# Attention 0: the values of both units of a tile multiplied together, with three buffers of turned probabilities

## The edit

The values of the two units of a tile are multiplied in one group of twice the length, in every second step and after the last one; the steps between have no values. The first unit's turned probabilities must therefore be kept a step longer: `probT` has three buffers, two alternate for the even units and the third holds the odd ones. Number, shape and data of the matmuls, transposes, copies and reductions are the same.

```diff
--- before.py
+++ after.py
@@ -707,6 +707,7 @@
     QUAD = KT // 2
     BANK0_DVE = set(range(XFILLS + 1, UNITS, 2))
     QUAD_DMAS = JH0 * 4
+    PROBS = TT + 1
 
     COPY_STEP = {f + 1: f for f in range(XFILLS)}
     for t in range(KT - 1):
@@ -727,11 +728,16 @@
         k_stack = sb("k_stack", [P, 2, NKV0, S], F32R)
         v0 = sb("v0", [P, 2, TT, KV0])
         prob = sb("prob", [P, 2, JH0, S])
-        probT = sb("probT", [P, 2, TT, JH0, P])
+        probT = sb("probT", [P, PROBS, TT, JH0, P])
         negmax = sb("negmax", [P, 2, JH0])
         sums = sb("sums", [P, 2, TT, JH0])
         recip_head = sb("recip_head", [P, 2, TT, JH0])
         recip = sb("recip", [P, 2, TT, JH0, HD0])
+
+        def probs_of(n):
+
+            return PROBS - 1 if n % TT else n // TT % (PROBS - 1)
+
         recipT = sb("recipT", [P, S])
         oT = sb("oT", [P, KT, S])
         psS = es.enter_context(nc.psum_tensor("a_psS", [P, 4, HALF_N], F32))
@@ -967,24 +973,23 @@
                                                    prob[:, n % 2, j, kt * P:(kt + 1) * P], ident[:, :])
                     last.then_inc(psT_full[kt], 1)
 
-            def values(b, u, n):
-                t, qb = n // TT, n % TT
-                if qb == 0:
-                    pe.wait_ge(o_ready, KT * b + t + 1)
+            def values(b, u, t):
+
+                pe.wait_ge(o_ready, KT * b + t + 1)
                 for kt in range(TT):
-                    pe.wait_ge(psT_copied[kt], UNITS * b + n + 2)
-                for kt in range(TT):
-                    for j in range(JH0):
-                        head = (t // REP0) * JH0 + j
-                        nc.tensor.matmul(psO[j * HD0:(j + 1) * HD0, 0, qb * P:(qb + 1) * P],
-                                         v0[:, u, kt, head * HD0:(head + 1) * HD0], probT[:, n % 2, kt, j, :],
-                                         start=(kt == 0), stop=(kt == TT - 1))
-                if qb == TT - 1:
-                    pe.wait_ge(recip_ready, KT * b + t + 1)
-                    for s in range(TT):
-                        last = nc.tensor.transpose(psO[:, 1, s * P:(s + 1) * P],
-                                                   recip[:, t % 2, s, :, :].rearrange("p j c -> p (j c)"), ident[:, :])
-                    last.then_inc(psO_full, 1)
+                    pe.wait_ge(psT_copied[kt], UNITS * b + TT * t + TT + 1)
+                for qb in range(TT):
+                    for kt in range(TT):
+                        for j in range(JH0):
+                            head = (t // REP0) * JH0 + j
+                            nc.tensor.matmul(psO[j * HD0:(j + 1) * HD0, 0, qb * P:(qb + 1) * P],
+                                             v0[:, u, kt, head * HD0:(head + 1) * HD0],
+                                             probT[:, probs_of(TT * t + qb), kt, j, :], start=(kt == 0), stop=(kt == TT - 1))
+                pe.wait_ge(recip_ready, KT * b + t + 1)
+                for s in range(TT):
+                    last = nc.tensor.transpose(psO[:, 1, s * P:(s + 1) * P],
+                                               recip[:, t % 2, s, :, :].rearrange("p j c -> p (j c)"), ident[:, :])
+                last.then_inc(psO_full, 1)
 
             for f in range(XFILLS):
                 transposed_x(0, 0, f, True)
@@ -1022,14 +1027,14 @@
                             scores(b, i, u, n + 2)
                         elif more:
                             scores(b + 1, i + u, 1 - u, n + 2 - UNITS)
-                        if n:
-                            values(b, u, n - 1)
+                        if n and n % TT == 0:
+                            values(b, u, n // TT - 1)
                         if more:
                             query_step(b + 1, 1 - u, n)
                         else:
                             for quarter, kt in update_steps.get(n, ()):
                                 update_part(quarter, kt)
-                    values(b, u, UNITS - 1)
+                    values(b, u, KT - 1)
 
             with pe.Fori(0, PAIRS - 1) as i:
                 body(i, False)
@@ -1106,7 +1111,7 @@
                             split(b + 1, COPY_STEP[n])
                         if n in BANK0_DVE:
                             dve.wait_ge(psT_full[0], UNITS * b + n + 1)
-                            nc.vector.tensor_copy(probT[:, n % 2, 0, :, :],
+                            nc.vector.tensor_copy(probT[:, probs_of(n), 0, :, :],
                                                   psT[:, 0, :].rearrange("p (j q) -> p j q", j=JH0)).then_inc(psT_copied[0], 1)
                         if n % 2:
                             t = n // 2
@@ -1165,7 +1170,7 @@
                             if kt == 0 and n in BANK0_DVE:
                                 continue
                             act.wait_ge(psT_full[kt], UNITS * b + n + 1)
-                            nc.scalar.copy(probT[:, n % 2, kt, :, :],
+                            nc.scalar.copy(probT[:, probs_of(n), kt, :, :],
                                            psT[:, kt, :].rearrange("p (j q) -> p j q", j=JH0)).then_inc(psT_copied[kt], 1)
                         if n + 2 < UNITS:
                             exponentials(b, n + 2)
```

## The program it belongs to

```python
def _L0_xattn_ref(hidden_states, encoder_hidden_states, wq, wk, wv, wo, ln_w):
    x = _rmsnorm(hidden_states, ln_w)
    q = jnp.einsum('bqd,hd->bqh', x, wq).reshape(B, Qlen, N_HEADS, HEAD_DIM)
    k = jnp.einsum('bkd,hd->bkh', encoder_hidden_states, wk).reshape(B, Klen, N_KV_HEADS, HEAD_DIM)
    v = jnp.einsum('bkd,hd->bkh', encoder_hidden_states, wv).reshape(B, Klen, N_KV_HEADS, HEAD_DIM)
    ...
    scores = jnp.einsum('bhqd,bhkd->bhqk', q, k) / np.sqrt(HEAD_DIM).astype(np.float32)
    attn = jax.nn.softmax(scores.astype(jnp.float32), axis=-1).astype(q.dtype)
    out = jnp.einsum('bhqk,bhkd->bhqd', attn, v)
    out = out.transpose(0, 2, 1, 3).reshape(B, Qlen, HIDDEN)
    return jnp.einsum('bqh,dh->bqd', out, wo)
```

## Baseline

| | |
|---|---|
| median of 3 runs | 1449.82 us (1449.79 to 1450.27) |
| the profiled execution: its own time, its span | 1453.11 us, 1451.3 us |
| mean granted TensorE clock | 0.971 |
| busy: PE, PEld, DVE, ACT, POOL | 93%, 72%, 62%, 48%, 19% |
| 300 to 400 us, in attention 0: PE, DVE, ACT busy | 95.27, 70.91, 70.45 us |
| value matmuls (L979) in the stage | 2048 records, from 187.3 to 681.4 us |

### Its profile

The page is one execution under the profiler, slowest core; times in us unless marked ns, Lnnn a source line. Parts: engine busy times, 40 slices in busy tenths (PEclk is TensorE's granted clock), DMA queues, the critical chain, the costliest instruction groups (busy, mean ns, idle before and its releaser), DMA issues. The chain is left out here.

```text
span 1451.3 us, 26112 instructions
## 1 busy us (share of the span) xinstructions
PE 1345.4 (93%) x9807; PEld 1048.3 (72%) x9815; DVE 899.8 (62%) x1451; ACT 690.6 (48%) x1762; POOL 280.8 (19%) x333
## 2 busy tenths in 40 slices
PE   6998799989999999987999999999968999998388
PEld 6998788879888898964788878888834455454144
DVE  4353377667767767665333245668846678885697
ACT  4221077766767777674111010103216666665296
POOL 0010001101010110011011014223222444443223
PEclk9999899999999999998999999999979999999789
DMA  6742564554535455473635446111335554443123
GB/s 227 254 154 77 108 143 111 140 133 102 139 82 145 113 141 156 102 204 111 227 124 194 162 142 253 37 58 45 94 87 124 119 119 104 100 103 85 48 98 145
DMA packets 137315, 185.44 MB, mean 128 GB/s; under 512 B 31703, under 2 KB 101463, under 8 KB 137200
## 3 DMA queue, kind: packets, MB, share of 16 engines
q1 hardware_dynamic: 137200, 183.82, 44.6%
HBM read 88.57 MB, written 35.29 MB: 85 GB/s over the span
## 5 line engine op out<-in xcount | busy, mean ns | idle before, releaser
L1151 ACT ACTIVATE a_prob<-a_psS,a_negmax 128x256 f32<-128x256 f32 x512 | 237.3, 484 | 153.9 <-DVE a_negmax L1063 153.9
L1063 DVE TENSOR_REDUCE a_negmax<-a_psS 128x4 f32<-128x1024 f32 x128 | 154.0, 1204 | 71.2 <-PE a_psS L956 69.6
L931 PE MATMUL a_psQ<-a_xT_hi,wide 128*128 128x256 f32 x912 | 171.0, 288 | 1.4 <-DVE a_q_lo L1058 1.0
L1378 PE MATMUL m_psY<-wide,m_a_hi 128*128 128x512 f32 x512 | 160.1, 394 | 6.8 <-DVE m_a_lo L1426 6.8
L1378 PE MATMUL m_psY<-w_ffn,m_a_hi 128*128 128x512 f32 x512 | 158.3, 390 | 0.0
L966 PE MATMUL a_psT<-ident,a_prob 128*128 128x128 f32 x1024 | 138.1, 279 | 14.8 <-issue 6.1
L931 PEld LDWEIGHTS a_psQ<-a_xT_hi,wide 128*128 128x128 f32 x912 | 138.8, 189 | 10.2 <-issue 5.8
L966 PEld LDWEIGHTS a_psT<-ident,a_prob 128*128 128x128 f32 x1024 | 116.8, 144 | 24.3 <-issue 13.1
L1168 ACT COPY a_probT<-a_psT 128x512 f32<-128x512 f32 x208 | 116.1, 611 | 37.1 <-PE a_psT L966 36.1
L931 PE MATMUL a_psQ<-a_xT_lo,wide 128*128 128x256 f32 x456 | 127.5, 280 | 0.0
L881 POOL COPY a_recip<-a_recip_head 128x256 f32<-128x256 f32 x64 | 25.7, 401 | 522.6 <-DVE a_recip_head L1114 522.6
(11 more groups left out here) (222 smaller groups left out, 2639.9 us busy)
## 6 DMA issues: line engine op xcount, KB each, us to landing
a_q_stack<-a_q_hi SPq DMA_DIRECT2D x128, 128.0 KB, 2.4
a_q_stack<-a_q_lo SPq DMA_DIRECT2D x128, 128.0 KB, 2.6
b_q_stack<-b_q_hi SPq DMA_DIRECT2D x128, 128.0 KB, 2.4
c_raw<-lay_ctxT SPq DMA_DIRECT2D x16, 512.0 KB, 4.9
rows<-in_x SPq DMA_DIRECT2D x8, 1024.0 KB, 6.7
scratch_o<-a_oT SPq DMA_DIRECT2D x16, 512.0 KB, 3.0
m_x<-in_x SPq DMA_DIRECT2D x8, 1024.0 KB, 5.9
scratch_x<-m_x SPq DMA_DIRECT2D x8, 1024.0 KB, 5.1
```

The source lines that it names most:

```text
L931: last = nc.tensor.matmul(bank[:, 0:S], w[:, kt, t * P:(t + 1) * P], a[:, kt, :], start=(kt == 0 and w is wq.hi and a is xT_hi), stop=(kt ...
L1063: nc.vector.tensor_reduce(negmax[:, n % 2, :], psS[:, bank:bank + 2, :].rearrange("p a (j k) -> p (a j) k", k=S), AX_X, ALU.max, negate=Tr ...
L1151: last = nc.scalar.activation(prob[:, n % 2, j, :], psS[:, 2 * (n % 2) + j // 2, (j % 2) * S:(j % 2 + 1) * S], ACT.Exp, bias=negmax[:, n % ...
L1378: last = nc.tensor.matmul(psY[:, 2 * t + h, :], a[:, u, kt, rows_t], m[:, kt, cols], start=(kt == 0 and a is a_hi and m is w.hi), stop=(kt ...
```

## Measured

New time over old: 0.9982, so close to no change.

| | before | after |
|---|---|---|
| median | 1449.88 us (1446.86 to 1452.65, 20 runs) | 1446.97 us (1444.19 to 1450.43, 20 runs) |
| ratio of after to before | | 0.9982, 95% interval 0.9974 to 0.9990 |
| the profiled execution: its own time, its span | 1453.11, 1451.3 us | 1446.42, 1444.6 us |

The kernel is 2.9 us faster, 0.18%, where 12 us were forecast. In the first seven batches these lengths mostly repeat within 0.1 us; the exceptions are named with the table.

The account below looks back on a forecast made before the run. The prediction took TensorE to set the pace in attention 0: 49 tiles at 0.25 us save 12 us, all on the path, giving 1438 us, with 1431 to 1447 us for eight times in ten.

Parts of the forecast that it names:

- TensorE sets the pace in the middle steps: In attention 0, TensorE's groups in a middle step follow one another with no idle time.
- What merging saves, 0.25 us a tile: Per tile up to 0.35 us: value group 0.18, first query pair 0.11, scores 0.06; 0.25 us taken.
- the meeting of scores and query: Scores directly followed by query, new in this order, would cost some of the 0.35 us a tile, leaving 0.25 us.
- Only the first tile of each batch is lost: Of 56 tiles in seven batches, each batch's first lies where TensorE waits anyway and gives nothing; 49 remain.
- All of it lies on the path: The whole saving of 49 tiles, 12 us, shortens the kernel's time; the last batch gives nothing.
- The stated way to a slower kernel: Odd steps leave 0.57 us less for copies and split; half of 56 tiles wait 0.6 us, about 1455 us; slower 0.04.
- The exponentials lose no slack, the buffer costs nothing: Two value groups still lie between scores and the transposes two units later; the third buffer costs no instruction.

## Review

### Why the prediction was wrong

The forecast was 1438 us, 12 us less: 0.25 us for each of 49 tiles, all of it on the path. Measured were 1446.97 us, 2.9 us less. The main cause: moving value matmuls out of the odd steps helps only where TensorE sets the length of an odd step, and in four of the eight odd steps of a batch (1, 3, 7 and 13) other engines set it as soon as they were gone. With VectorE's layer norm work moved out from ahead of the split in two of those steps, and nothing else changed, the changed kernel took 1440.4 us, ratio 0.9938 to the kernel before instead of 0.9982; the same move without the merge gave 0.9993 (0.9982 to 1.0004). That the median of 1446.97 us lies just inside the stated range of 1431 to 1447 us is chance: two steps of the reasoning failed, and one term was larger than forecast.

- **TensorE sets the pace in the middle steps.** Right for steps 5, 6, 8 to 12, 14 and 15: there the lengths changed by the same amounts in every batch (3.50 to 2.77 us, about 3.71 to 4.15 us, 5.13 to about 5.5 us in step 10). For these steps the reading of the timeline stands.
- **What merging saves, 0.25 us a tile.** Right in kind, a little small: 0.73 us from the odd step less about 0.43 us for the even one, 0.30 us; the last tile of a batch shows it directly, 4.45 to 4.13 us. Its parts by the timeline: the doubled value group 1.01 us against two of 0.57, 0.13 us saved; scores ahead of query 0.55 us against 0.65 ahead of values, 0.10 us; the query's first pair 0.24 us against 0.34, 0.10 us. The forecast had 0.18, 0.06 and 0.11 us for the three, so the first was put too high and the second too low, and it took off 0.10 us for the meeting of scores and query. That cost did not come.
- **Only the first tile of each batch is lost.** This step failed. The 0.30 us is the difference of two larger numbers, and where an odd step has another floor the 0.43 us is paid and the 0.73 us is not received. Step 1 stayed at 3.17 us, waiting for ScalarE's copy, and step 3 gave about 0.28 us. Steps 2 and 4 grew by 0.39 and 0.34 us, so steps 1 to 4 came out 0.46 us a batch longer. With tiles 0 and 1 taken out of the merge, and the norm work moved as above, steps 1 to 4 were back at the 13.92 us of before, and that kernel took 1437.31 us, ratio 0.9910. (That this is about the forecast 12 us less is a coincidence: it is six tiles of 0.30 us in seven batches, where the forecast had seven of 0.25 us.)
- **All of it lies on the path.** This failed too, in steps 7 and 13. The query of those steps waits until VectorE has split the query bank into its high and low part, and VectorE had the layer norm's work for a later batch ahead of that split, 1.53 us of it in step 12. The values of steps 7 and 13 had covered this; without them the scores ended and the query waited, 0.48 us in one step 13 of the trace. Steps 7 and 13 took 4.54 and 4.84 us, and 4.18 us each once that work stood behind the split: 0.36 + 0.66 = 1.02 us in six batches, 6.1 us. Batch 6, which has no such work, took 4.18 us in step 13 with the merge alone. Its step 7 has other work of VectorE's ahead of the split and gave only 0.20 us (5.67 to 5.47).
- **The stated way to a slower kernel.** The prediction named this mechanism, that only scores and query remain between two transpose groups for the copies and the split, and priced it at 1455 us: half of 56 tiles waiting 0.6 us each, 16.8 us on top of the 1438 us. Mechanism and price were near the truth: by the steps, 27 odd steps (1 and 3 in seven batches, 7 and 13 in six, 7 in batch 6) fell short of their 0.73 us by 14.7 us together, 0.54 us each. What was wrong was its place as an unlikely rival, given a chance of 0.04 to be slower, beside a main sum with no such waits. The kernel still came out a little faster because the full saving was 16.8 us, 56 tiles of 0.30 us, and not 12.
- **The exponentials lose no slack, the buffer costs nothing.** Both fit: with three buffers and the old order the ratio was 1.0001 (0.9989 to 1.0013), and the steps paced by TensorE showed no new wait on ScalarE.

The sum, worked out from the steps: 8 tiles x 0.30 x 7 batches = 16.8 us; less steps 1 and 3, 0.73 + 0.45 = 1.18 us in seven batches, 8.3 us; less steps 7 and 13, which gave 0.33 and 0.15 us (4.99 to 4.84) in place of 0.73 each, 0.98 us in six batches, 5.9 us; less step 7 of batch 6, which gave 0.20 us, 0.5 us. That leaves 2.1 us, against 2.9 us measured. Taken directly from the two traces, steps 1 to 15 of the seven batches became 3.4 us shorter together; the rounded 0.43 us is a little too much for steps 2, 4, 10 and 12. Step 0 is in neither sum: in batch 2 alone it differs by 1.6 us between the two traces, for no reason that the runs show. The last batch is left out of it: its steps 0 to 13 went from 54.59 to 53.44 us in the two traces, but took 52.5 to 54.7 us in the other kernels, without order.

Why steps 1 to 3 had so little to give can be seen in ScalarE's timeline of the changed kernel, in step 3 and around it:

```profile
378.58 1.13 ACT L1173 COPY a_probT<-a_psT 128x512 f32<-128x512 f32 x2
379.53 0.56 ACT L1156 ACTIVATE a_prob<-a_psS,a_negmax 128x256 f32<-128x256 f32 x1
...
380.88 0.57 ACT L1156 ACTIVATE a_prob<-a_psS,a_negmax 128x256 f32<-128x256 f32 x1
...
381.33 1.18 ACT L1173 COPY a_probT<-a_psT 128x512 f32<-128x512 f32 x2
```

One unit's copies and exponentials follow one another without idle time and repeat after 2.75 us (378.58 to 381.33), close to the 2.80 us that steps 2 and 3 took before. Step 1 has a longer chain: ScalarE stood idle 1.33 us until VectorE's maxima came, at 374.01 us, and then worked without a pause up to the copy at 375.83 us for which the transposes of step 2 wait. The Trainium skill, page "TensorEngine Tiling (Array Packing)", section "PSUM Bottleneck", warns that after a 4 times speed-up of TensorE by tiling the copies out of PSUM may become the bottleneck. No run here changes the tiling, and TensorE became faster by grouping; in steps 1 to 3 the trace shows a limit of the same kind, in which the exponentials and the split have a share beside the copies.

The slack could have been read before the change. In the kernel's old timeline the query of step 13 began 0.71 us after the values' start, in the steps around it 0.57 or 0.58 us: 0.14 us of wait already. What was taken out ahead of a query that already waited could only turn into more wait. In steps 1 to 3 it could be read from ScalarE's copies, which already came every 2.75 us (376.01, 378.76 and 381.51 us).

### What to carry to other kernels

When work on the busiest engine is moved from one step to the next, don't sum the saving over the pair: ask of each step it leaves whether another engine's chain fits into the shortened step, and count the step it enters as a full cost. Start-to-start distances of one group over all steps of a loop show this at once; a step a tenth of a microsecond longer than its twins marks a chain that has no slack left. After such a merge, look at what an engine that works ahead (here the layer norm of a later batch) does just before the hand-over that became short, and move it behind; and merge only where the engine that saves is also the one that sets the step.

### What the runs showed of the hardware

A group of value matmuls in 32-column tiles has a fixed cost at its end that merging removes once: the records start 0.025 us apart, and the next full-tile record starts 0.20 us after the last of them begins (a 16-record group of 0.64 us whose last record is 0.27 us long, so it starts 0.37 us in, and the group takes 0.57 us). The group of 32 takes 1.01 us, not 2 x 0.57. In the same traces four full-tile scores take 0.55 us ahead of full-tile query matmuls and 0.65 us ahead of value tiles. Ahead of the x transposes, which are plain float32 like the values but full tiles, they took 0.56 us where nothing waited (311.28 to 311.84 us, changed kernel), so the 0.1 us on the way in goes with the small tiles rather than with the data type. The further 0.1 us in the first query pair (0.34 us behind values, 0.24 us behind scores) can't be put down to the tile size: behind the full-tile float32 transposes of the reciprocals the pair also took 0.32 us (417.10 to 417.42 us). Its cause stays open. The Trainium skill, page "TensorE: Matmul & The Clock Gate", section "Single matmul latency", puts the drain through the array at about 175 ns for a single bf16 matmul on the full array. The 0.20 us seen here is of that size, but no run here shows that the drain is what the next tile waits for.
